# A gated delta-rule attention with a mixture of experts: diagonal blocks moved by DMAs, two levels of a product joined, new orders of work

### What is the reference?

```python
x = L0_attn_x                                  # (16, 512, 256)
x = x + attn(layernorm(x))                     # 8 heads of 128
x = x + ffn(layernorm(x))                      # 8 experts, the best 2, and a shared one

# attn, for each head:
q, k, v = (silu(causal_conv4(x @ W.T)) for W in (Wq, Wk, Wv)); q, k = scaled rms norms
g = -exp(A_log) * softplus(x @ Wfa.T @ Wfb.T + dt_bias)      # decay of each channel
beta = sigmoid(x @ Wb.T)
def step(S, inputs):
    S = S * exp(g_t)[..., None]
    delta = b_t * (v_t - k_t @ S)
    S = S + outer(k_t, delta)
    return S, q_t @ S
out = rms_norm(o) * o_norm_w * sigmoid(x @ Wga.T @ Wgb.T)
return out @ Wo.T
```

### Which lines change?

SP's queue now copies the diagonal 32 by 32 blocks of q.k into `LA`, and those of T into `T64` and `TT`, by ten small DMAs per head, in place of six copies of ACT and of four block transposes of DVE (one whole transpose into `TC` stays). Levels 0 and 1 are one product of 64 columns: `kq` holds undecayed odd steps beside the decayed ones, which a new ACT copy fills, and the decay of level 0 is put into `kq_init`. Level 5 multiplies only the blocks that are used. The forget gate's projection `project_f` takes three products of split operands in place of one of plain float32, and the split of the weights grows from 768 to 1024 columns. `project_out` writes its first half into another bank and waits for less. The orders of all engines are new, the first three heads have orders of their own, and some buffers share memory. The diff is cut to its core.

```diff
-        kq = [sb(f"kq{p}", [P, 2 * SEQ]) for p in range(3)]
...
+        kq = [sb(f"kq{p}", [P, 4 * SEQ]) for p in range(3)]
...
+        def both_decayed(j):
+            return kq[j % 3][:, :].rearrange("p (g z c) -> p g z c", g=2, z=2)[:, :, 1, :]
+
+        def decayed(j, g, n):
+
+            at = (2 * g + 1) * SEQ + n * P
+            return kq[j % 3][:, at:at + P]
...
         def out_banks(j):
-            return (bank[0], bank[1]) if j < LAST else (bank[6], bank[7])
+            return (bank[7], bank[1]) if j < LAST else (bank[7], bank[6])
...
-            for j in range(2, NHEAD):
+            def load_parameters(j):
                 for done, value in (("g_mm", j - 1), ("conv_done", 3 * (j - 1)), ("p_lo", j - 1), ("amp_ok", j - 1)):
                     sp.wait_ge(s[done], value)
                 sp.dma_start(par[j % 2][:, :], params[j % HEADS]).then_inc(par_in[j % 2], 16)
+
+            def place_at(j):
+
+                sp.wait_ge(s["low_ev"], LOW * (j + 1))
+                after(sp, s["o_mm"], NCH * (j - 1))
+                for at in range(0, P, QUAD):
+                    rows = slice(at, at + QUAD)
+                    sp.dma_start(LA[j % 2][rows, SEQ:2 * SEQ].rearrange("p (n c) -> p n c", c=P)[:, :, at:at + QUAD],
+                                 slot(j, QK)[rows, :].rearrange("p (n c) -> p n c", c=QUAD)).then_inc(s["at_ev"], 16)
+
+            def place_t(j):
+
+                sp.wait_ge(s["t_upd"], NT * (j + 1))
+                after(sp, s["x_mm"], NX * j)
+                for at in (0, QUAD):
+                    rows = slice(at, at + QUAD)
+                    sp.dma_start(T64[rows, :].rearrange("p (n c) -> p n c", n=NCH)[:, :, at:at + QUAD],
+                                 TC[rows, 0:SLOT].rearrange("p (n c) -> p n c", n=NCH)).then_inc(s["t64_ok"], 16)
+                sp.wait_ge(s["tt_upd"], NT * (j + 1))
+                after(sp, s["z_mm"], NCH * (j - 1))
+                for at in range(0, P, QUAD):
+                    rows = slice(at, at + QUAD)
+                    sp.dma_start(TT[j % 2][rows, :].rearrange("p (n c) -> p n c", c=P)[:, :, at:at + QUAD],
+                                 TC[rows, SLOT:2 * SLOT].rearrange("p (n c) -> p n c", n=NCH)).then_inc(s["tt_ok"], 16)
+
+            sp.wait_ge(s["zero_ok"], 1)
+            load_parameters(2)
+            for j in range(NHEAD):
+                if j + 3 < NHEAD:
+                    load_parameters(j + 3)
+                place_at(j)
+                place_t(j)
...
             def parameters_low(j):
                 pool.wait_ge(s["p_hi"], j + 1)
-                pool.tensor_tensor(wlo[j % 2][:, :], par[j % 2][:, QKV:FB], whi[j % 2][:, :].bitcast(F32), ALU.subtract
+                pool.tensor_tensor(wlo[j % 2][:, :], par[j % 2][:, QKV:GB], whi[j % 2][:, :].bitcast(F32), ALU.subtract
...
             def parameters_high(j):
                 act.wait_ge(par_in[j % 2], 16 * (j // 2 + 1))
                 after(act, s["v_mm"], j - 1)
-                act.activation(whi[j % 2][:, :], par[j % 2][:, QKV:FB], ACT.Copy).then_inc(s["p_hi"], 1)
+                act.activation(whi[j % 2][:, :], par[j % 2][:, QKV:GB], ACT.Copy).then_inc(s["p_hi"], 1)
...
             @of_head
+            def odd_copy(j):
+
+                after(act, s["lvl_mm"], PRODS * (j - 3) + 1)
+                act.wait_ge(s["silu_done"], 3 * j + 2)
+                dst = kq[j % 3][:, :].rearrange("p (g z m f) -> p g z m f", g=2, z=2, f=4)[:, :, 0, :, 2:4]
+                src = kqr[j % 2][:, :].rearrange("p (g m a b) -> p g m a b", g=2, a=2, b=2)[:, :, :, :, 1]
+                act.activation(dst, src, ACT.Copy).then_inc(s["odd_ok"], 1)
+
...
-            def at_blocks(j):
-
-                act.wait_ge(s["low_ev"], LOW * (j + 1))
-                after(act, s["o_mm"], NCH * (j - 1))
-                for at in range(0, P, QUAD):
-                    rows = slice(at, at + QUAD)
-                    dst = LA[j % 2][rows, SEQ:2 * SEQ].rearrange("p (n c) -> p n c", c=P)[:, :, at:at + QUAD]
-                    ins = act.activation(dst, slot(j, QK)[rows, :].rearrange("p (n c) -> p n c", c=QUAD), ACT.Copy)
-                ins.then_inc(s["at_ev"], 1)
...
-            def t64_diagonal(j):
-
-                act.wait_ge(s["t_upd"], NT * (j + 1))
-                after(act, s["x_mm"], NX * j)
-                for at in (0, QUAD):
-                    rows = slice(at, at + QUAD)
-                    ins = act.activation(T64[rows, :].rearrange("p (n c) -> p n c", n=NCH)[:, :, at:at + QUAD],
-                                         TC[rows, 0:SLOT].rearrange("p (n c) -> p n c", n=NCH), ACT.Copy)
-                ins.then_inc(s["t64_ok"], 1)
...
+            def fa_low(b):
+                dve.wait_ge(s["fa_ev"], b + 1)
+                dve.tensor_tensor(faloT[b][:, :], b_q[:, :], fahiT[b][:, :].bitcast(F32), ALU.subtract).then_inc(s["fa_lo"], 1)
+
...
             def kq_init(j):
+
                 dve.wait_ge(s["decay_done"], j + 1)
                 dve.wait_ge(s["silu_done"], 3 * j + 2)
                 after(dve, s["o_mm"], NCH * (j - 2))
-                dve.tensor_tensor(kq[j % 3][:, :].rearrange("p (g c) -> p g c", g=2),
-                                  kqr[j % 2][:, :].rearrange("p (g c) -> p g c", g=2),
-                                  a[j % 2][:, :].unsqueeze(1).broadcast_to([P, 2, SEQ]), ALU.mult
-                                  ).then_inc(s["kq_start"], 1)
+                dst = both_decayed(j).rearrange("p g (m a b) -> p g m a b", a=2, b=2)
+                src = kqr[j % 2][:, :].rearrange("p (g m a b) -> p g m a b", g=2, a=2, b=2)
+                dve.tensor_tensor(dst[:, :, :, :, 0], src[:, :, :, :, 0],
+                                  every_other(a[j % 2][:, :], 0).unsqueeze(1).broadcast_to([P, 2, SEQ // 4, 2]), ALU.mult)
+                dve.wait_ge(s["tot_step"], (LEVELS - 1) * j + 1)
+                dve.tensor_tensor(dst[:, :, :, :, 1], src[:, :, :, :, 1],
+                                  tot_view(j % 2, 1).rearrange("p (m a) -> p m a", a=2).unsqueeze(1
+                                  ).broadcast_to([P, 2, SEQ // 4, 2]), ALU.mult).then_inc(s["kq_start"], 1)
...
             def t_turn(j, l):
 
                 dve.wait_ge(s["t_upd"], NT * j + l)
-                if l < LOW - 1:
-                    after(dve, s["y_mm"], NX * (j - 1) + LOW - 1)
-                    dve.transpose(TC[:, SLOT:2 * SLOT], TC[:, 0:SLOT]).then_inc(s["tt_upd"], 1)
-                    return
-                after(dve, s["z_mm"], NCH * (j - 1))
-                for at in range(0, P, QUAD):
-                    rows = slice(at, at + QUAD)
-                    ins = dve.transpose(TT[j % 2][rows, :].rearrange("p (n c) -> p n c", c=P)[:, :, at:at + QUAD],
-                                        TC[rows, 0:SLOT].rearrange("p (n c) -> p n c", c=QUAD))
-                ins.then_inc(s["tt_upd"], 1)
+                after(dve, s["y_mm"], NX * (j - 1) + LOW)
+                dve.transpose(TC[:, SLOT:2 * SLOT], TC[:, 0:SLOT]).then_inc(s["tt_upd"], 1)
...
             def project_f(j):
                 if j:
                     pe.wait_ge(s["conv_done"], 3 * (j - 1) + 1)
-                pe.wait_ge(par_in[j % 2], 16 * (j // 2 + 1))
-                pe.wait_ge(s["fa_ev"], j // HEADS + 1)
-                pe.matmul(b_q[:, :], par[j % 2][:, FB:FB + P], faT[j // HEADS][:, :], start=True, stop=True
-                          ).then_inc(s["f_mm"], 1)
+                pe.wait_ge(s["p_lo"], j + 1)
+                pe.wait_ge(s["fa_lo"], j // HEADS + 1)
+                three_products(b_q[:, :], whi[j % 2][:, FB:FB + P], wlo[j % 2][:, FB:FB + P], fahiT[j // HEADS][:, :],
+                               faloT[j // HEADS][:, :], True, True).then_inc(s["f_mm"], 1)
...
             def level(j, l):
+
                 w = 1 << l
-                if l:
-                    pe.wait_ge(s["kq_ready"], LEVELS * j + l)
-                    pe.wait_ge(s["kl_ready"], LEVELS * j + l)
+                if l == 1:
+                    pe.wait_ge(s["kq_start"], j + 1)
                 else:
-                    pe.wait_ge(s["kq_start"], j + 1)
-                    after(pe, s["high_ev"], 2 * j)
+                    pe.wait_ge(s["kq_ready"], PRODS * j + l - 1)
+                pe.wait_ge(s["kl_ready"], LEVELS * j + l)
                 if l == 1:
                     pe.wait_ge(s["kcopy"], j + 1)
+                    pe.wait_ge(s["odd_ok"], j + 1)
                     after(pe, s["kt_ev"], j)
-                if l >= 2:
+                if l == 2:
+                    after(pe, s["high_ev"], 2 * j)
+                if l > 2:
                     pe.wait_ge(s["low_ev"], LOW * j + l - 1)
-                left = kl[:, :] if l else kqr[j % 2][:, 0:SEQ]
-                right = kq[j % 3][:, :].rearrange("p (q m two h) -> p q m two h", q=2, two=2, h=w)[:, :, :, 1, :]
+                left = kl[:, :]
                 to = level_bank(l)
-                size = QUAD if l < LOW else P
-                cols = size // 2
```

(195 more changed lines are left out.)

637 lines of the change are left out of this document (387 added, 250 removed).

### What does the profiler show before the change?

One profiled execution on the slowest core, in us unless ns is written; L12 is line 12 of the kernel. 1 busy time (PEld: TensorE's weight loads), 2 busy tenths in 40 slices (PEclk: granted clock), 3 DMA queues, 4 the chain that ended last, 5 costly groups with the idle time before them and its releaser, 6 DMA issues.

```text
span 649.0 us, 25701 instructions; the slowest of 8 cores (633.8 to 649.0 us)
## 1 busy us (share of the span) xinstructions
PE 563.3 (87%) x10712; PEld 460.2 (71%) x10712; DVE 468.1 (72%) x1117; ACT 401.1 (62%) x943; POOL 265.8 (41%) x351
## 2 busy tenths in 40 slices
PE   1758889898999998989898989899988989889996
PEld 1646767676777876767776766678776778778885
DVE  4568686868697768786876968677687964686676
ACT  2567476767686757576767575757576655354452
POOL 6243543535354434343444544344253324223441
PEclk9868598979899899889798989897879998889999
DMA  8011010101010101010101010101000001111430
GB/s 232 29 34 35 4 36 2 36 3 36 2 38 3 37 2 37 3 36 3 36 3 37 2 36 3 36 3 36 3 4 2 4 6 49 36 62 54 126 97 33
DMA packets 8882, 20.65 MB, mean 32 GB/s; under 512 B 1088, under 2 KB 4416, under 8 KB 8768
## 3 DMA queue, kind: packets, MB, share of 16 engines
q1 hardware_dynamic: 8768, 19.01, 9.7%
HBM read 17.96 MB, written 1.05 MB: 29 GB/s over the span
## 4 chain that ended last, share of the span: by engine, by line
PE 57%; ACT 15%; DVE 13%; issue 11%; POOL 1%; DMA 1%; POOLq 0%; DVEq 0%; ACTq 0%
PE bank L1598 8%; PE bank L1451 7%; PE bank L1452 6%; PE bank L1453 6%; PE bank L1760 5%; PE bank L1700 4%; DVE kq L963 3%; PE bank L1675 3%; ACT junk L665 2%; PE bank L1731 2%; PE bank L1708 2%; ACT L479 2%; PE bank L1512 2%; PE bank L1716 2%; ACT kqr L555 2%
## 5 line engine op out<-in xcount | busy, mean ns | idle before, releaser
L336 POOL TENSOR_TENSOR kl<-kl,tot 128x256 f32<-128x256 f32 x96 | 65.0, 677 | 155.8 <-PE bank L1598 155.8
L1598 PE MATMUL bank<-kq,kl 128*32 128x32 f32 (+1 forms) x2304 | 82.3, 219 | 12.0 <-DVE kq L963 8.9
L1598 PEld LDWEIGHTS bank<-kq,kl 128*32 128x32 f32 (+1 forms) x2304 | 69.8, 131 | 26.2 <-issue 12.5
L963 DVE TENSOR_TENSOR kq<-kq,tot 128x512 f32<-128x512 f32 x96 | 84.7, 882 | 2.7 <-PE bank L1598 2.7
L1451 PE MATMUL bank<-xhi,whi 128*128 128x512 f32 x168 | 80.7, 480 | 3.1 <-DVE xall L1127 2.1
L1452 PE MATMUL bank<-xlo,whi 128*128 128x512 f32 x168 | 69.0, 411 | 0.0
L1453 PE MATMUL bank<-xhi,wlo 128*128 128x512 f32 x168 | 68.5, 408 | 0.0
L314 POOL TENSOR_TENSOR wlo<-wraw,whi 128x768 fp32r<-128x768 f32 x18 | 34.1, 1899 | 41.4 <-ACT whi L704 41.4
L1451 PEld LDWEIGHTS bank<-xhi,whi 128*128 128x128 f32 x168 | 33.5, 200 | 17.4 <-issue 10.5
L350 POOL TENSOR_TENSOR tot<-a 128x256 f32<-128x256 f32 x16 | 9.8, 613 | 77.2 <-ACT a L543 77.2
L1760 PE MATMUL bank<-wo_sb,ogT 128*128 128x256 f32 x128 | 35.9, 406 | 5.8 <-ACT ogT L672 5.8
(11 more groups left out here) (204 smaller groups left out, 1643.9 us busy)
## 6 DMA issues: line engine op xcount, KB each, us to landing
par<-params_dram SPq DMA_DIRECT2D x16, 519.0 KB, 3.7
wraw<-ffn_dram SPq DMA_DIRECT2D x18, 384.0 KB, 3.1
xall<-x_dram SPq DMA_DIRECT2D x2, 512.0 KB, 7.7
wo_sb<-wo_dram SPq DMA_DIRECT2D x1, 1024.0 KB, 10.6
out_dram<-xall SPq DMA_DIRECT2D x2, 512.0 KB, 2.9
wfa_sb<-wfa_dram SPq DMA_DIRECT2D x1, 128.0 KB, 3.6
wga_sb<-wga_dram SPq DMA_DIRECT2D x1, 128.0 KB, 3.3
wb_sb<-wb_dram SPq DMA_DIRECT2D x1, 8.0 KB, 3.1
```

Source lines behind the costliest of these rows:

```text
L336: pool.tensor_tensor(halves(kl[:, :], w)[:, :, 0, :], src, totr.broadcast_to([P, SEQ // (2 * w), w]), ALU.mult).then_inc(s["kl_ready"], 1)
L963: dve.tensor_tensor(view, view, totl.unsqueeze(1).broadcast_to([P, 2, m, w]), ALU.mult).then_inc(s["kq_ready"], 1)
L1598: ins = pe.matmul(dst, left[:, n * P + at:n * P + at + size], right[:, :, runs, :], start=True, stop=True)
```

### What were the times without the change?

| | |
|---|---|
| time, median of 3 runs | 647.23 us (645.66 to 650.61) |
| the profiled execution: its own time | 650.48 us |
| the profiled execution: span of its slowest core | 649.0 us |
| spans of the 8 cores | 633.8 to 649.0 us |
| TensorE (PE) busy | 563.3 us, 87% |
| its weight loads (PEld) | 460.2 us, 71% |
| VectorE (DVE) busy | 468.1 us, 72% |
| ScalarE (ACT) busy | 401.1 us, 62% |
| GpSimd (POOL) busy | 265.8 us, 41% |
| DMA | 20.65 MB, mean 32 GB/s |
| chain that ended last | PE 57%, ACT 15%, DVE 13%, issue 11% |

### Did it help?

The edit cost 2.2% of the run time.

The changed kernel took 661.08 us (median of 4 runs, 658.95 to 664.15), the kernel before 646.44 us (median of 4, 645.65 to 650.61). The ratio is 1.0217, 95% interval [1.0149, 1.0285]: slower, though the interval leaves open whether by 2%. The profiled executions took 658.95 and 650.48 us; the first is the fastest of its four, the second lies 0.13 us under the slowest of its own, so the two profiles show 8 us of the medians' 14.6 us. The heads reach further than to 500 us: head 15 starts there, and the last W is copied at 558.8 us before and 569.0 us after on the slowest cores.

The account below looks back on a forecast made before the run. TensorE was taken to bound the heads. Gains of 11 us (its work), 5 us (idle time) and 4 us (start) make 20 us, less 1 or 2 us for new waits: 629 us, range 613 to 645 us.

Parts of the forecast that it names:

- The clock: Granted clock: no term for it in the heads; the forecast cites only 0.68 from 20 to 80 us, at the start.
- TensorE's own work: Heads: level 5 gains 0.7 us, joined levels 0.2, forget projection same or 0.2 more; together 0.7 per head, 11 over 16.
- ACT and DVE: Heads: fewer copies, transposes and one multiply less take about 1 us per head from each; both are off the bound.
- Part of TensorE's idle time returns: Heads: of some 3.5 us TensorE idles per head, 0.3 us comes back as ACT and DVE do less; 5 us in all.
- The start: From 20 to 80 us, TensorE busy 44.7 of 60: starting the second head's projections early should give back 4 us.
- The named way to the other side: T copies before level 6 queue on SP; TensorE waits 2 us per head, 32 us lost against 20 gained, near 660.

### Why was the prediction wrong?

Forecast were 629 us and a gain of 20 us; the kernel took 661 us, 2.2% more than before. In the means of the cores the span grew by 7.9 us in the profiled executions. Of the 28 us between that and the forecast, about 11 lie in the twelve steady heads, 3 to 14 (12 us forecast, 0.6 measured), 4 at the start and 10.7 in the last heads.

**Main cause of the loss: the new order of the last heads.** The forecast multiplied a saving per head by 16 and had no term for the drain, in which the last heads run out without the next head's projections to fill TensorE. From the first tap copy of head 15 to the last W it takes 57.5 us before and 68.2 us after (means of the cores), with as many heads to finish: TensorE's waits grow from 4.3 to 10.1 us, for R, W and X above all, and its half-speed loss (half of the time at 1.2 GHz instead of 2.4) from 3.4 to 7.0 us. With the former order of that stretch alone, all else as changed, the drain took 61.5 us and the time was 1.0036 of before [0.9989, 1.0084], where the changed kernel has 1.0217 [1.0149, 1.0285]. Among ten kernels with the changed operations the drain took 68.2 to 73.2 us in the five with the new order and 61.1 to 62.3 us in the five with the former, whatever else was varied. Moving one expert product that stands early in it changed nothing (1.0173, drain 68.8 us); which operations matter is open. The 4 us from 57.5 to 61.5 us come with the changed operations, in waits and half-speed loss.

**The clock: a term left at nothing.** The forecast took the granted clock of the heads as given. Over four executions of the changed kernel the mean span of the cores is 652.4 us with 70.5 us of half-speed loss; over 24 executions of the kernel before it is 640.8 and 58.3 us. Span less that loss is 582 us in both: the work saved and the new waits cancel, and the mean span grew by as much as the half-speed loss. This places what the two profiles don't show of the 14.6 us between the medians, as the profiled execution of the changed kernel had the highest clock of its four. With the former order of the last heads alone, the mean span is 644.5 us with 66.6 us of loss, so that order is part of it. By the mean of the cores that kernel is still 1% above the kernel before (638.0 us in the same series). Where the rest of the lower clock comes from is open.

**TensorE's own work: right.** 0.7 us less per head was forecast; in twelve steady heads TensorE is busy 346.4 us before and 340.0 us after, 0.53 us per head, with 4.9 us more half-speed loss. By groups of instructions level 5 went from 1.7 to 0.9 us per head (0.7 was forecast as its gain), levels 0 and 1 from 0.9 to 0.7 us, and the forget projection from 1.1 to 1.3 us.

**ACT and DVE: right in size, in part by luck, and worth nothing.** About 1 us per head was to go from each; ACT's busy time fell by 19.8 us and DVE's by 20.1 us on the pages of the slowest cores, 1.2 us per head. On DVE the first multiply of `kq` did not grow "a little" but by 0.7 us, from 1.2 to 1.9; what made up for it was not forecast, the six multiplies between the levels, which went from a mean of 0.87 to 0.72 us, 0.9 us per head.

**"Part of TensorE's idle time returns": wrong in sign.** 0.3 us less per head was forecast; the waits of the steady stretch rose from 35.7 to 41.5 us, 0.48 us more per head. TensorE no longer waits 8.1 us for the transposes of T, but 5.4 us for T's own update, 11.1 us for DVE's last v taps ahead of the transposes of v, and 7.2 us instead of 2.1 for the residual stream ahead of a projection. Half a microsecond of work saved per head was handed back as waits, and the steady stretch stayed at 382 us. The wait for the v taps could not simply be removed: with the transposes of v three operations later, 13 us appeared ahead of the next operation, the half-speed loss went from 37.3 to 66.6 us, and the kernel took 1.0333 of before. Why the clock fell so far there is not settled: no run isolated it. No run removed the wait for the residual stream either.

The Trainium skill, "TensorE: Matmul & The Clock Gate", Part 1, says that the granted clock follows how busy the array has been lately. One head of the changed kernel agrees: a stretch with TensorE busy 9.6 of 12.1 us is followed by 13.6 us at half speed. Other rows don't show it so plainly: with the transposes of v later, the clock fell to half within 4 us in which TensorE was busy throughout, after 9.8 us with 9.0 busy.

**The start: wrong.** 4 us were to come back; the stretch to head 3 took 111.8 us before and 111.7 us after. The second head's projections do start earlier, but the forget projection then waits 9.4 us for the convolution's taps on DVE, against 5.2 us before.

**The named way to the other side did not happen.** The T copies were to cost up to 2 us per head behind SP's queue, and the time to end near 660 us. They landed in a median of 1.8 and 1.9 us, and TensorE waited for them 3.5 us in twelve heads, 0.3 us each; that the time came out near 660 us all the same is chance. The Trainium skill, "DMA: Bandwidth & Descriptors", "Anatomy of one DMA — SWDGE (gpsimd) path", puts the fixed cost of a DMA issued from GpSimd at some 2 us; these, issued from SP, landed close to that, in medians of 1.8 to 2.6 us. With ACT and DVE copying again, the kernel took 1.0138 of before [1.0066, 1.0210] in the new orders, and in the old ones 1.0108 against 1.0148 with the DMAs: no difference that can be told.

**What an operation is worth hung on the order.** In the former orders throughout, the changed operations took 1.0148 of before [1.0073, 1.0223]. There, with level 5 multiplying whole blocks again, the steady stretch fell from 387.1 to 379.2 us, the waits from 43.1 to 38.1 and the half-speed loss from 38.8 to 29.0 us, on four cores of one execution. In the new orders the same whole blocks cost: 389.2 us against 381.5, with waits of 43.8 against 41.5 and a half-speed loss of 34.8 against 37.3 us, and 1.0310 of before [1.0239, 1.0380]. So the half-speed loss fell in both, but only in the former orders by more than the added work. Read together, the new loop order repaired what the smaller product had cost in the old one, and the new drain lost it; no single run shows that chain.

### What carries over to other kernels?

Cut the trace into fill, steady stretch, drain and end, and forecast each by itself: a new order can win nothing in the loop and lose 11 us where it runs out. Work taken from the busiest engine is worth time only if nothing waits at that place: look at what the removed instruction covered, since a product between a copy and its reader may be filler as well as work. Price an order and an operation together: undone alone, the smaller level 5 cost time in one order and saved it in another, as far as one execution of the former tells. Compare the half-speed loss beside the waits, over all executions and not the profiled one alone.

### What did the runs show of the hardware?

A kernel with fewer waits on TensorE can be slower by its clock: with the transposes of v three operations later in the loop, TensorE's waits in twelve heads fell by 4.2 us, but the half-speed loss rose by 29.3 us, and the low clock was the same on both dies. The loss also differs by core within one execution, though each core has the same work: in the profiled execution of the changed kernel the mean granted clock of the cores goes from 0.882 to 0.921, and their spans from 636.0 us (at 0.921) to 657.2 us (at 0.891). In the steady heads the multiplies of `kq` between the levels on DVE took 0.67 to 0.68 us on average where no GpSimd instruction overlapped them; where one did, they took 1.01 us before and 0.76 us after.
